# Experts' up-projection by three fp16 products, with the gated product turned two tiles late and multiplied three tiles late

### Which function is being tuned?

```python
scores = softmax(xf @ Wg); weights, indices = top_k(scores, 4)      # 32 experts
for e in range(32):
    tok, w = the tokens that chose e (at most 2048), and their weights
    out = (silu(xf[tok] @ W1[e]) * (xf[tok] @ W3[e])) @ W2[e] * w[:, None]   # 256 -> 128 -> 256
    y = y.at[tok].add(out)
z = the same gated form for all tokens with shared weights, width 256
x = x + y + z                                                      # xf = layernorm(x)
```

### What does the change do?

W1 and W3 of all experts become pairs of fp16 halves, high and low, in the place where the float32 weights lie (shifted by four units so that the halves can be written behind the reading). For that ScalarE sums the weights' absolute values in eight instructions of 2048 elements to a partition at the start of route, which gives a power of two as their scale, and then 16 high halves (ScalarE) and 16 low halves (VectorE) of 1024 elements each are written during route. The tokens are scattered as two fp16 halves in the same number of bytes, the high half by ScalarE's copy, the low by a new subtraction on VectorE. In experts the rows are turned by four fp16 products with an identity, and the up-projection is six fp16 products of 256 columns (high by high, high by low, low by high, for two halves of the depth). The gated product is turned two tiles late, not one, and multiplied by W2 three tiles late, not two, with three buffers HB. Some small tiles share memory with others; the first attention keeps wo, bo and CT in the four spare units. Abridged:

```diff
+UNIT = 2 * HID
+CHUNK = 4
+CHUNKS_OF_W = KC * EXPERTS // CHUNK
...
+    class ExpertWeights:
+        def __init__(self, stack):
+            self.words = space(stack, "W13", [P, CHUNK + KC * EXPERTS, UNIT])
+            self.spare = self.words[:, 0:CHUNK, :].rearrange("p i n -> p (i n)")
+            self.whole = self.words[:, CHUNK:, :]
+            self.halves = self.words[:, 0:KC * EXPERTS, :].bitcast(F16).rearrange("p i (k n) -> p i k n", k=2)
...
+        def sizes(self, act, lo, hi):
+            n = 2 * CHUNK
+            for i in range(lo, hi):
+                act.wait_ge(self.sized, i)
+                act.activation(self.spare.bitcast(BF16), self.whole[:, i * n:(i + 1) * n, :].rearrange("p i n -> p (i n)"),
+                               ACT.Abs, accum_out=self.sums[:, i:i + 1]).then_inc(self.sized, 1)
+        def reach(self, dve):
+            dve.wait_ge(self.sized, CHUNKS_OF_W // 2)
+            dve.tensor_reduce(self.top[:], self.sums[:], X_AXIS, ALU.add).then_inc(self.topped, 1)
+        def turn_top(self, pe):
+            pe.wait_ge(self.topped, 1)
+            pe.transpose(self.psE[0:1, 0:P], self.top[:], ident[:]).then_inc(self.turned, 1)
...
+        def high(self, act, i):
+            act.wait_ge(self.scaled, 1)
+            act.wait_ge(self.low_s, i)
+            act.activation(self.halves[:, i * CHUNK:(i + 1) * CHUNK, 0, :], self.whole[:, i * CHUNK:(i + 1) * CHUNK, :],
+                           ACT.Identity, scale=self.scale[:, 0:1]).then_inc(self.high_s, 1)
+        def low(self, dve, i):
+            dve.wait_ge(self.high_s, i + 1)
+            dve.scalar_tensor_tensor(out=self.halves[:, i * CHUNK:(i + 1) * CHUNK, 1, :],
+                                     in0=self.whole[:, i * CHUNK:(i + 1) * CHUNK, :], scalar=self.scale[:, 0:1],
+                                     in1=self.halves[:, i * CHUNK:(i + 1) * CHUNK, 0, :],
+                                     op0=ALU.mult, op1=ALU.subtract).then_inc(self.low_s, 1)
...
     def route(...):
...
+                def rows_low(m, u):
+                    dve.wait_ge(rows_hi, m + 1)
+                    dve.tensor_tensor(halves[u][:, :, D:2 * D], XC[u][:], halves[u][:, :, 0:D],
+                                      ALU.subtract).then_inc(rows_s, 1)
...
                     place(m, u)
+                    rows_low(m, u)
                     if m == 0:
+                        W13.power(dve, own)
                         gate(1, 1)
+                    if m == 1:
+                        W13.spread_out(dve)
...
+                    if m >= 1 and m + 1 < MACROS:
+                        for i in (2 * m - 2, 2 * m - 1):
+                            W13.low(dve, i)
...
                 gate(0, 0)
+                W13.reach(dve)
...
-                    act.activation(XN[u][:, :, 0:D], XC[u][:], ACT.Copy).then_inc(rows_s, 1)
+                    act.activation(halves[u][:, :, 0:D], XC[u][:], ACT.Copy).then_inc(rows_hi, 1)
...
+                act.wait_ge(W13.loaded, 16 * 2 * KC)
+                W13.sizes(act, 0, 4)
                 turned_out(0, 0)
+                W13.sizes(act, 4, 6)
                 exps(0)
+                W13.sizes(act, 6, CHUNKS_OF_W // 2)
                 turned_out(1, 1)
...
                     pe.wait_ge(chosen_s, m + 1)
...
+                    if m == 0:
+                        W13.turn_top(pe)
...
     def experts(...):
...
-        XT = [space(st, "XT", [P, KC, P]) for _ in range(2)]
+        XT = [in_ctx("XT", [P, 2, KC, P // 2], F16) for _ in range(2)]
...
+                                   scale=W13.scale[:, 1:2]).then_inc(silu_s, 1)
...
-                    dve.tensor_tensor(HB[u % 2][:], SG[u % 2][:], psH[u % 2][:, HID:], ALU.mult).then_inc(h_out, 1)
+                    dve.scalar_tensor_tensor(out=HB[j % 3][:], in0=psH[u % 2][:, HID:], scalar=W13.scale[:, 1:2],
+                                             in1=SG[u % 2][:], op0=ALU.mult, op1=ALU.mult).then_inc(h_out, 1)
...
-                    for c in range(KC):
-                        last = pe.transpose(psX[u % 2][:, c], XG[:, u, c * P:(c + 1) * P], ident[:])
+                    rows = XG[:, u, 0:D].bitcast(F16).rearrange("p (k c n) -> p k c n", k=2, c=KC)
+                    for k in range(2):
+                        for c in range(KC):
+                            last = pe.matmul(psX[u % 2][:, k, c], rows[:, k, c], ident_h[:], start=True, stop=True)
...
-                    for c in range(KC):
-                        last = pe.matmul(psH[v][:], XT[v][:, c], w13[c][:, ds(e * (2 * HID), 2 * HID)],
-                                         start=c == 0, stop=c == KC - 1)
+                    terms = [(c, x, k) for c in range(KC) for x, k in ((0, 0), (0, 1), (1, 0))]
+                    for i, (c, x, k) in enumerate(terms):
+                        last = pe.matmul(psH[v][:], XT[v][:, x, c], w13[c][:, ds(e * (2 * UNIT) + k * UNIT, UNIT)],
+                                         start=i == 0, stop=i == len(terms) - 1)
...
                     up(j, u % 2, expert(j))
...
-                    if not below(j, 1):
-                        turn_h(j - 1, (u + 1) % 2)
                     if not below(j, 2):
-                        down(j - 2, u % 2, expert(j - 2))
+                        turn_h(j - 2, u % 2)
+                    if not below(j, 3):
+                        down(j - 3, (u + 1) % 2, expert(j - 3))
                     if not from_end(j, ETILES, 2):
                         turn_x(j + 2, (u + 2) % AHEAD, g + 1 if u >= AHEAD - 2 else g)
```

More of the change, by code:

```diff
@@ L484, in products, with enter, load_up, power @@
                 last.then_inc(self.q_done, 1)
+    class ExpertWeights:
[4 more added lines that the diff above has]
+            self.halves = self.words[:, 0:KC * EXPERTS, :].bitcast(F16).rearrange("p i (k n) -> p i k n", k=2)
+            self.sums = space(stack, "w_sums", [P, CHUNKS_OF_W // 2])
+            self.top = space(stack, "w_top", [P, 1])
+            self.most = space(stack, "w_most", [1, 1])
+            self.exp = space(stack, "w_exp", [1, 1], I32)
+            self.bits = space(stack, "w_bits", [1, 2], I32)
+            self.pair = space(stack, "w_pair", [1, 2])
+            self.scale = space(stack, "w_scale", [P, 2])
+            self.loaded = nc.alloc_semaphore("experts_weights_loaded")
+        def enter(self, psE):
+            self.psE = psE
+            self.sized, self.topped, self.turned, self.paired, self.spread_s, self.scaled, self.high_s, self.low_s = (sem(s) for s in (
+                "w_sized", "w_topped", "w_turned", "w_paired", "w_spread", "w_scaled", "w_high", "w_low"))
+        def load_up(self, sp):
+            for c in range(KC):
+                for j, n in enumerate(("w1", "w3")):
+                    sp.dma_start(self.whole[:, c * EXPERTS:(c + 1) * EXPERTS, j * HID:(j + 1) * HID],
+                                 a[n][:, c * P:(c + 1) * P, :].rearrange("e p h -> p e h")).then_inc(self.loaded, 16)
+        def sizes(self, act, lo, hi):
[10 more added lines that the diff above has]
+            pe.transpose(self.psE[0:1, 0:P], self.top[:], ident[:]).then_inc(self.turned, 1)
+        def power(self, dve, own):
+            dve.wait_ge(self.turned, 1)
+            own.done(dve.tensor_reduce(self.most[:], self.psE[0:1, 0:P], X_AXIS, ALU.max))
+            own.done(dve.tensor_scalar(self.exp[:], self.most[:].bitcast(I32), 23, None, ALU.arith_shift_right))
+            own.done(dve.tensor_scalar(self.exp[:], self.exp[:], 15, None, ALU.max))
+            dve.tensor_scalar(self.bits[:, 0:1], self.exp[:], -1, 268, ALU.mult, ALU.add)
+            own.done(dve.tensor_scalar(self.bits[:, 1:2], self.exp[:], -14, None, ALU.add))
+            dve.tensor_scalar(self.pair[:].bitcast(I32), self.bits[:], 23, None,
+                              ALU.logical_shift_left).then_inc(self.paired, 1)
+        def spread(self, pe):
+            pe.wait_ge(self.paired, 1)
+            pe.matmul(self.psE[:, 0:2], ones[0:1, :], self.pair[:], start=True, stop=True).then_inc(self.spread_s, 1)
+        def spread_out(self, dve):
+            dve.wait_ge(self.spread_s, 1)
+            dve.tensor_copy(self.scale[:], self.psE[:, 0:2]).then_inc(self.scaled, 1)
+        def high(self, act, i):
[9 more added lines that the diff above has]
+                                     op0=ALU.mult, op1=ALU.subtract).then_inc(self.low_s, 1)
@@ L1001, in attend, with route @@
         st.close()
-    def route(norm, counts, plan_all, own_f, next_w, load_down):
+    def route(norm, W13, counts, plan_all, own_f, next_w, load_down):
         st = ExitStack()
@@ L1015, in route @@
         pos, pen, dl, el, sc = (in_b1(n, [P, MT, EXPERTS]) for n in ("pos", "pen", "dl", "el", "sc"))
-        spread = in_b1("spread", [P, 2, 2, P])
+        spread = prod.rearrange("p t k e -> p (t k e)").rearrange("p (a b n) -> p a b n", a=2, b=2)
         mx, sm, rs = (space(st, n, [P, MT]) for n in ("mx", "sm", "rs"))
-        top = [space(st, "top", [P, MT, 8]) for _ in range(2)]
```

(90 more changed lines are left out.)

19 lines of the change are left out of this document (11 added, 8 removed).

### What does the profiler show before the change?

One profiled execution on the slowest core, in us unless ns is written; L12 is line 12 of the kernel. 1 busy time (PEld: TensorE's weight loads), 2 busy tenths in 40 slices (PEclk: granted clock), 3 DMA queues, 4 the chain that ended last, 5 costly groups with the idle time before them and its releaser, 6 DMA issues. The chain is left out here.

```text
span 1346.2 us, 27233 instructions
## 1 busy us (share of the span) xinstructions
PE 1171.7 (87%) x8528; PEld 812.1 (60%) x8528; DVE 770.7 (57%) x2032; ACT 521.4 (39%) x1049; POOL 433.9 (32%) x559
## 2 busy tenths in 40 slices
PE   7689999788876199999996277999969999999998
PEld 4367777655544188888885145877745455555554
DVE  4257777677854066667664874888853434334331
ACT  6545555333230035544542265565531222222221
POOL 5221112157777455565564352222100000000000
PEclk9889999888879599999999588999979999999999
DMA  8199100116256555555551930000000000000000
GB/s 178 27 310 391 47 1 2 43 66 120 95 175 207 172 178 159 155 184 166 153 156 37 385 122 12 2 1 1 2 1 1 16 17 16 1 16 16 16 16 16
DMA packets 100741, 123.77 MB, mean 92 GB/s; under 512 B 33985, under 2 KB 76052, under 8 KB 100632
## 3 DMA queue, kind: packets, MB, share of 16 engines
q1 hardware_dynamic: 86807, 87.98, 22.2%
q0 software_dynamic: 13824, 34.38, 7.2%
HBM read 61.78 MB, written 64.72 MB: 94 GB/s over the span
## 5 line engine op out<-in xcount | busy, mean ns | idle before, releaser
L1743 PE MATMUL psA<-H,B 128*128 128x512 f16 x1024 | 223.5, 379 | 0.0
L1668 DVE SCALAR_TENSOR_TENSOR H<-psA,H 128x512 f16<-128x512 f32 x128 | 88.3, 690 | 208.7 <-ACT H L1711 208.7
L1424 POOL DMA_INDIRECT y_rows<-YB,pair x160 | 155.5, 972 | 119.4 <-issue 60.3
L1711 ACT ACTIVATE H<-psA 128x512 f16<-128x512 f32 x128 | 76.4, 597 | 252.7 <-PE psA L1743 252.7
L1743 PEld LDWEIGHTS psA<-H,B 128*128 128x128 f16 x1024 | 100.1, 98 | 119.3
L1534 PE MATMUL psH<-W,XT 128*128 x640 | 165.8, 382 | 0.0
L1085 POOL DMA_INDIRECT x_rows<-XN,slot_s x128 | 130.4, 1019 | 54.1 <-issue 53.1
L876 ACT ACTIVATE PHT<-psT 128x512 f16<-128x512 f32 (+1 forms) x192 | 93.8, 521 | 119.4 <-PE psT L936 119.0
L812 DVE TENSOR_REDUCE mx<-psS 128x8 fp32r<-128x616 f32 x128 | 101.5, 794 | 52.9 <-PE psS L915 51.0
L819 DVE TENSOR_TENSOR PLT<-psT,PHT 128x512 f16<-128x512 f32 (+1 forms) x192 | 109.3, 595 | 25.7 <-ACT PHT L876 25.7
L1534 PEld LDWEIGHTS psH<-W,XT 128*128 128x128 f32 x640 | 109.7, 191 | 8.9 <-issue 0.4
(11 more groups left out here) (218 smaller groups left out, 2117.2 us busy)
## 6 DMA issues: line engine op xcount, KB each, us to landing
XG<-x_rows SPq DMA_DIRECT2D x160, 134.0 KB, 2.8
y_rows<-zero_row SPq DMA_DIRECT2D x4, 4096.0 KB
G<-y_rows SPq DMA_DIRECT2D x7, 2048.0 KB, 10.2
x_rows<-zero_row SPq DMA_DIRECT2D x33, 134.0 KB, 2.9
X<-in_x SPq DMA_DIRECT2D x8, 512.0 KB, 7.1
QT<-in_w SPq DMA_DIRECT2D x1, 4096.0 KB, 17.8
out_x<-OUT SPq DMA_DIRECT2D x8, 512.0 KB, 2.9
y_rows<-YB,pair POOLq DMA_INDIRECT x160, 3.4
```

What stands on the lines that cost most here:

```text
L1424: pool.indirect_dma_start(y_rows[:, :], bass.IndirectOffsetOnAxis(ap=pair[u // HALF][:, u % HALF:u % HALF + 1], axis=0), YB[u][:], None, b ...
L1668: dve.scalar_tensor_tensor(out=H[layer][1][:, o], in0=psA[k % 4][:], scalar=0.0, in1=H[layer][0][:, o], op0=ALU.max, op1=ALU.subtract).the ...
L1711: act.activation(H[layer][0][:, o], psA[k % 4][:], ACT.Relu).then_inc(hi, 1)
L1743: last = pe.matmul(psA[k % 4][:], W[:, c, o * P:(o + 1) * P], src[part][:, c], start=n == 0, stop=n == 2 * n_in - 1)
```

### How long did it take before?

| what | value |
|---|---|
| median of 3 runs | 1349.66 us (1348.08 to 1350.85) |
| the profiled execution | 1347.9 us, span 1346.2 us |
| TensorE busy over the span | 1171.7 us (87%) |
| VectorE, ScalarE, GpSimd busy | 770.7, 521.4, 433.9 us |
| experts, stretch 680 to 720 us: TensorE, VectorE, ScalarE, GpSimd busy | 40.00, 26.52, 16.23, 23.92 us |
| the same stretch: granted TensorE clock, DMA share | 1.00, 0.46 |
| last scatter of route issued, first gather of experts issued | at 457.62 and 462.74 us |

### What was expected?

The prediction took GpSimd to pace route and TensorE to pace experts. From 1349.7 us it took off 34 in experts and added 7 in route, giving 1323 us, range 1313 to 1336.

### Did it help?

Run time went up by 0.75%.

The kernel became slower: 1359.56 us (median of 8 runs, 1356.81 to 1362.33) against 1349.52 us for the kernel before beside it, a ratio of 1.0075 with a 95% interval of 1.0064 to 1.0086, so 10 us.

The account below looks back on a forecast made before the run.

Parts of the forecast that it names:

- TensorE's floor of a tile: In experts, TensorE sets the pace; six fp16 products and four fp16 turns make a tile about 1.41 us, 0.21 less.
- The lead-in of route: Before route's first scatter: sums of weights delay the first copy about 5 us, waiting for all eight adds about 1.
- The halves hide behind GpSimd's pace, except perhaps 1 or 2 us: In route, making the fp16 halves stays hidden while GpSimd paces the scatters, costing perhaps 1 or 2 us.
- 160 tiles save 34 us: In experts, every one of 160 tiles takes 0.21 us less, 34 us in all.
- VectorE and GpSimd stay below TensorE's pace: In experts, VectorE needs about 1.1 us a tile and GpSimd about 1.28, below TensorE's 1.41.
- the later turns keep their latency hidden: In experts, turning the gated product later keeps its latency hidden behind the shorter tiles; no separate size given.
- The forecast's way to end slower: Experts save only 6 us and route loses 10: 1354 us; slower by over 0.2% was given 0.04.
- The turns at their loads' pace: In experts, short fp16 turns run at their weight loads' pace, near 0.1 us each; a tile takes 1.59 us.
- fuller queues of VectorE and ScalarE: In route, more work queued on these two engines loses 10 us, within the 1354 us case.

### Why was the prediction wrong?

I forecast 1323 us (34 us gained in experts, 7 lost in route); it became 1359.6, slower. **The main cause:** what makes the fp16 halves runs in route, ahead of and beside the scatters that set that stage's pace, and makes it 18.6 us longer (197.1 to 215.7 us from opening to last scatter), while the experts gained only 11.1 us. With the weights' conversion and the tokens' low halves left out of route (the weights are then zeros), the same experts made the kernel 8.8 us faster than before (ratio 0.9935, 0.9917 to 0.9953). Of the 37 us between forecast and time, 23 are gain that did not arrive in the experts, 12 are loss in route beyond the forecast 7, and some 3 lie between the two stages and behind the last turn.

**TensorE's floor of a tile: right.** Forecast 1.41 us after 1.63, measured 1.42. Six fp16 products of 256 columns and four fp16 turns run at the rate read from the feed-forward stage; their weight loads stay hidden.

**The lead-in of route: right in its larger part, lucky in the rest.** Forecast 6 us for the first scatter, 5 by four sums of weights ahead of the first copy and 1 by the wait for all eight; measured 284.99 - 278.92 = 6.1. The first copy came 4.7 us later; with the measuring of the weights left out, 4.8 us of the lead-in went and the kernel became 5.5 us faster. The last 1.2 us were not the wait for the sums: they stayed when the weights were not converted at all (19.6 us from the opening to the first scatter, 18.4 in the kernel before) and went with the subtraction for the tokens' low halves (18.5), for which the forecast had no term.

**"The halves hide behind GpSimd's pace, except perhaps 1 or 2 us": the step that failed in route.** The stretch from first to last scatter grew by 12.6 us. That GpSimd hardly waited for data in the kernel before said that VectorE was just in time, not by how much: there it was 0.96 us late at one group already. Now VectorE makes, in the same order as the places that the scatters need, two low halves of weights for a group (1.28 us each, with waits for ScalarE's high half between them) and a subtraction of 1.22 us; the third group of scatters waited 5.34 us for that subtraction. And an engine that paces can be slowed without waiting: the 128 scatters were busy for 136.0 us, not 130.4. The trace shows one of 2.16 us in place of 0.97 that started 0.04 us behind VectorE's subtraction and ended 0.98 us after it. The Trainium skill, "SBUF — State Buffer", section "SBUF: two separate sides", says that a VectorE operation with two inputs in SBUF and a GpSimd operation that reads SBUF shut each other out for a whole instruction; the trace agrees for the scatter, since the subtraction has two such inputs, and with it left out the scatters took 130.7 us again. It doesn't show the other half: all eight subtractions took 1.21 or 1.22 us, though four of them started beside a running scatter. The kernel before could have told this: there a scatter of 2.10 us started behind a VectorE instruction of 2.22 us with two inputs and ended 0.85 us after it. By the kernel's time, making the weights' halves was worth 6.2 us and the tokens' subtraction 7.2 us, each uncertain by almost 4; route itself became 3.7 and 5.2 us shorter, and the last 2.8 of its 18.6 us stay open.

**"160 tiles save 34 us": the step that failed in the experts, mis-sized by three.** I multiplied the gain of the usual tile by the number of tiles. Between first and last turn 11.1 us were saved, since 22.5 us went into stalls, where the kernel before had almost none (0.2 us in sum at its pace of 1.63). Some 20 of them have a place:

- About 6 us to the list of rows for the scatters. I wrote that VectorE and GpSimd stay below TensorE's pace and that the later turns keep their latency hidden; both are true of means and of TensorE's inputs. But the list has two buffers of four tiles, and a tile's scatter now goes out a tile later while its buffer is wanted sooner, so VectorE waited up to 2.87 us for scatters to land and TensorE behind it. With four buffers the waits fell from 10.7 to 0.4 us, the turns took 8.4 us less (2.5 of them at tiles 5 to 7, before the list was ever waited for), and the kernel became 9.0 us faster than the change. Turning and multiplying one tile earlier removed the waits too, but then TensorE waited for the gated product and the median tile took 1.54 us, so nothing was won.
- About 8 us to TensorE's own queue. Every eight tiles it loads eight experts' numbers (20 loads of about 0.7 us). In the kernel before such a load vanished behind a tile of 1.63 us; now it costs 0.3 us and more at two tiles. With four buffers and fixed experts' numbers the loss fell from 9.5 to 1.3 us, and the kernel became 10.0 us faster than with four buffers alone; whether the loads or the address sums that went with them were to blame, the run doesn't tell.
- 6.4 us at tiles 5 to 7, where TensorE waited 3.4 us for a gather and then ran at half its clock; this was seen and not experimented on.

The forecast's way to end slower, 1354 us, had two parts. The turns at their loads' pace, 1.59 us a tile, did not happen. Ten us lost in route to fuller queues of VectorE and ScalarE did, and more: 18.6. That this way came nearer the measured time than the forecast is owed to its second part; the small gain that it gave the experts, 6 us, came for another reason, the stalls.

### What carries over to other kernels?

Before moving work to "idle" engines, ask in which stage it lands and who paces that stage: 11 us of shorter products in one stage were paid for with 18.6 us in another, and that an engine never waits for data does not tell how much slack its feeder has. When a stage's pace drops from 1.63 to 1.42 us, go through everything that was hidden behind the old pace (buffers that come back from a DMA, register loads, the first gathers), at the worst tile and not at the mean. The floor times the count is a bound of the gain; here a third of it arrived.

### What did the runs show that I had not expected?

**A wait of 3 us can cost TensorE its clock as well.** Behind the ninth gather the program issues a load of 1 MB for the last stage. The stretches of the kernel after (length, then busy time and instructions of TensorE, its weight loads, VectorE, ScalarE, GpSimd; granted clock, DMA share, GB/s):

```profile
490.00:495.00 5.00, 5.00 (x45) 4.18 (x44) 3.63 (x13) 3.35 (x8) 1.95 (x2) 1.00 0.44 88
495.00:500.00 5.00, 1.86 (x16) 1.25 (x14) 2.25 (x8) 1.26 (x3) 2.92 (x3) 0.92 1.00 346
500.00:505.00 5.00, 4.75 (x25) 3.77 (x26) 1.03 (x3) 1.62 (x4) 0.50 (x1) 0.50 0.36 130
```

and of the kernel before around the same load:

```profile
478.00:482.00 4.00, 2.74 (x15) 1.97 (x14) 1.36 (x5) 1.02 (x3) 2.31 (x3) 1.00 1.06 375
482.00:490.00 8.00, 8.00 (x46) 6.75 (x45) 5.18 (x19) 3.30 (x10) 3.89 (x4) 1.00 0.45 146
```

With the DMA share at 1.00 TensorE waited 3.4 us for a gather, and came back at a granted clock of 0.50, the lower of its two levels (1.2 of 2.4 GHz): the next tiles took 2.77 and 2.09 us. In the kernel before, with one turn of 3.22 us at the same load, the clock stayed at 1.00. So the faster kernel used its gathers up sooner, waited longer and then ran slower, 6.4 us in all against 1.6. The length of the wait doesn't decide it alone. With four buffers for the list of rows TensorE waited 3.38 us for the same gather, and its clock stayed at 1.00:

```profile
497.00:502.00 5.00, 1.62 (x15) 1.07 (x13) 1.53 (x5) 0.99 (x3) 2.38 (x3) 1.00 1.08 384
502.00:507.00 5.00, 5.00 (x44) 3.96 (x42) 3.61 (x13) 3.27 (x8) 1.95 (x2) 1.00 0.15 55
```

There the stall took 3.9 us in all, so the lower clock cost the change about 2.5 us. The other five kernels with fp16 products waited 3.0 to 4.2 us at this place, and the clock fell in all of them; why not in this one stays open.

**Loading registers is dear for TensorE.** Eight numbers took 0.59 to 0.80 us on its queue, as long as half a tile, and the six products of a tile need 640 register sums in 160 tiles (46 ns each) where the four of before needed 160 and 160 simpler ones (32 ns).
